# Splitting the first scan's state products into fp16 halves, and moving elementwise work to GpSimd

## The chip, the cores and the metric

The kernel runs on one core of one Trainium2 chip. The metric is the device time of the core in microseconds (us); the median of three runs of the kernel before is 708.1 us, from 706.76 to 708.39.

## The reference

The input x has 128 sequences of 64 steps with 256 features; cond is a [128, 256] vector per sequence that starts every recurrence. Four layers are added to x one after the other (residuals):

```python
x = x + L0(x)   # h_t = tanh(h_{t-1} @ Wh + x_t @ Wx + b), h_0 = cond
x = x + L1(x)   # weight modulated by cond and normalised, applied over a reshaped x
x = x + L2(x)   # GRU of 64 steps, tanh(h @ Wp + bp) in place of the state after every 4th step
x = x + L3(x)   # gated recurrence of 64 steps with sigmoid and tanh gates
```

The change is in the first of them, L0: a plain recurrence, in which h_t must be finished before h_{t+1} can begin. Results are fp32.

## The kernel before, in words

The features lie on the 128 partitions in two halves (k or f, 0 and 1), the 128 sequences are the columns. X, all 64 steps of it, stays in SBUF as fp32.

**The first scan** is the loop `for t in range(T)` that stands once on each engine. TensorE (L836 to L850) multiplies the state of step t-1 by Wh into the step's two PSUM banks (f = 0, 1), in the order k0f0, k0f1, k1f0, k1f1, and then issues `rnn_input(t + 2)`, the products of Wx with x two steps ahead, which depend on no state. All of these are fp32 products, which the trace shows as two records each. ScalarE (L459 to L474) takes tanh of the two banks into `hT` (four steps deep) and increments rnn_h[f]; from step 4 on it first waits until x plus state of step t-4 is summed. VectorE (L645 to L678) adds `hT` to X (L675, which increments x1_ready); SyncE stores the sums four steps at a time and reloads them in another layout into E, the input of L1.

**Work that fills the other engines during this scan**, its step written out by hand: VectorE finds the largest element of x (`input_peak`) and of the weights (`weight_peak`), derives powers of two from them as scales (`weight_scales`, `activation_scale`), and subtracts the high fp16 half of each of the 13 weight chunks from the fp32 weight (`weight_low`, L594, steps 25 to 37). ScalarE writes the high halves (L451, steps 24 to 36). From step 47 on VectorE multiplies E by y (`modulate`, L637), ScalarE writes the high half of the product (L456) and GpSimd the low half (L393). The last two scans already run on such fp16 halves: a product of two fp32 matrices is made of high x high, high x low and low x high.

**After the scan** the L1 products run (TensorE about 121 to 168 us), and then a second loop over the 64 steps in which the L2 and L3 recurrences run together, one step apart. W, the fp32 weights of these, lies in the second half of E, so that E's second half is loaded only after all low halves of the weights are made (L312).

The order on each engine is the order in the code; engines wait for one another by semaphores. `w0` holds Wx and Wh, `L1T` is a buffer of eight slots that L1's output comes back through after the scan.

## Time and profile before

| what | value |
|---|---|
| median of 3 runs | 708.1 us |
| the profiled execution | 707.31 us |
| its span | 705.4 us |
| TensorE busy | 694.7 us, 98% |
| VectorE, ScalarE, GpSimd busy | 509.1, 441.8, 403.7 us |
| mean granted TensorE clock | 0.996 |

```profile
## 2 busy tenths in 40 slices
PE   9999999899999999999999999999999999999995
DVE  3696755685677777777777777777777777777775
POOL 1400034752666666676666676667666666766663
PEclk9999999999999999999999999999999999999998
```

These lines cut the span into 40 slices of 17.6 us; a digit is the busy share in tenths. The first scan is the first seven slices, and there TensorE (PE) is full. VectorE (DVE) is partly busy, GpSimd (POOL) nearly idle for four of the seven.

### The profile page before, as it was taken

Reading aid. Unit: us, or ns where it says so; the run is one execution under the profiler, and the core shown is the slowest. Engines: PE = TensorE matmul, PEld = TensorE weight load, DVE = VectorE, ACT = ScalarE, POOL = GpSimd, SP = SyncE. Lnnn points to the kernel's source line nnn. Section 1 sums busy time; section 2 is a strip of 40 time slices with the busy share of each in tenths; the row PEclk is TensorE's granted clock in tenths of the full one; section 3 lists DMA queues with packets and bytes.
Section 4 is the critical chain, followed back from the end, with each engine's and each line's share of the span. In section 5 each row is a group of like instructions: output and inputs, shape, how many; then the busy total and the mean of one; then the engine's idle time right before and its main releaser. Section 6 shows DMA issues by size and latency. Waiting matters only on the chain.

```text
span 705.4 us, 25249 instructions
## 1 busy us (share of the span) xinstructions
PE 694.7 (98%) x10678; PEld 669.3 (95%) x10678; DVE 509.1 (72%) x1215; ACT 441.8 (63%) x1118; POOL 403.7 (57%) x500
## 2 busy tenths in 40 slices
PE   9999999899999999999999999999999999999995
PEld 9999999546999999999999999999999999999995
DVE  3696755685677777777777777777777777777775
ACT  2336455691666666766666676766666676666663
POOL 1400034752666666676666676667666666766663
PEclk9999999999999999999999999999999999999998
DMA  9975356355101010110101010101011010100010
GB/s 355 411 236 178 121 165 189 121 214 210 55 18 54 18 46 29 36 48 17 55 17 46 18 47 18 51 21 47 18 46 46 19 49 23 40 2 33 2 40 23
DMA packets 44304, 56.15 MB, mean 80 GB/s; under 512 B 2728, under 2 KB 36520, under 8 KB 43176
## 3 DMA queue, kind: packets, MB, share of 16 engines
q1 hardware_dynamic: 43376, 52.25, 21.2%
q10 hardware_dynamic: 816, 2.29, 1.0%
q8 instruction: 84, 1.38, 0.8%
q14 instruction: 28, 0.23, 0.1%
HBM read 29.37 MB, written 24.90 MB: 77 GB/s over the span
## 4 chain that ended last, share of the span: by engine, by line
PE 97%; POOL 1%; DMA 1%; SPq 1%; ACT 0%; DVE 0%; issue 0%; DVEq 0%; ACTq 0%; POOLq 0%
PE bank L814 97%; DMA E<-X 1%; SPq L274 1%; POOL E L393 0%; ACT outT L481 0%; POOL oh L428 0%; DVE product L637 0%; ACT E L456 0%; POOL x_lo L431 0%; ACT hT L464 0%; DVE h L736 0%; DVE X L675 0%; DVE bank L742 0%; DVE X L746 0%; DVE X L739 0%
## 5 line engine op out<-in xcount | busy, mean ns | idle before, releaser
L814 PE MATMUL bank<-x_hi,W_hi 128*128 128x128 f16 x1536 | 220.0, 219 | 2.9 <-POOL x_lo L431 2.3
L814 PE MATMUL bank<-x_hi,W_lo 128*128 128x128 f16 x1536 | 220.0, 219 | 0.0
L814 PE MATMUL bank<-h_hi,W_hi 128*128 128x128 f16 x1340 | 186.1, 219 | 0.0
L814 PE MATMUL bank<-h_hi,W_lo 128*128 128x128 f16 x1340 | 186.0, 219 | 0.0
L814 PEld LDWEIGHTS bank<-x_hi,W_hi 128*128 128x128 f16 x1536 | 150.5, 98 | 3.8 <-POOL x_lo L431 2.5
L814 PEld LDWEIGHTS bank<-x_hi,W_lo 128*128 128x128 f16 x1536 | 150.5, 98 | 0.1
L814 PE MATMUL bank<-x_lo,W_hi 128*128 128x128 f16 x1536 | 148.9, 219 | 0.0
L481 ACT ACTIVATE bank<-bank,small,undo_sum 128x128 f32<-128x128 f32 x286 | 106.3, 430 | 48.8 <-PE bank L814 48.8
L814 PEld LDWEIGHTS bank<-h_hi,W_hi 128*128 128x128 f16 x1340 | 131.4, 98 | 0.0
L814 PEld LDWEIGHTS bank<-h_hi,W_lo 128*128 128x128 f16 x1340 | 131.4, 98 | 0.0
L814 PE MATMUL bank<-h_lo,W_hi 128*128 128x128 f16 x1340 | 129.9, 219 | 0.0
L404 POOL TENSOR_TENSOR x_lo<-X,x_hi 128x256 f16<-128x256 f32 x64 | 42.9, 671 | 113.3 <-ACT x_hi L487 113.3
L814 PEld LDWEIGHTS bank<-x_lo,W_hi 128*128 128x128 f16 x1536 | 102.3, 98 | 0.0
L481 ACT ACTIVATE cT<-bank,small,undo_sum 128x128 f32<-128x128 f32 x128 | 51.6, 454 | 73.7 <-PE bank L814 73.7
L424 POOL TENSOR_TENSOR X<-X,h 128x256 f32<-128x256 f32 x64 | 61.4, 959 | 50.3 <-DVE h L723 50.3
L814 PEld LDWEIGHTS bank<-h_lo,W_hi 128*128 128x128 f16 x1340 | 88.5, 98 | 1.0
L464 ACT ACTIVATE hT<-bank,small 128x128 f32<-128x128 f32 x128 | 40.0, 364 | 62.8 <-PE bank L814 62.8
L481 ACT ACTIVATE outT<-bank,small,undo_sum 128x128 f32<-128x128 f32 x128 | 51.6, 453 | 34.2 <-PE bank L814 34.2
L814 PE MATMUL bank<-X,w 128*128 128x128 f32 x512 | 68.2, 277 | 0.0
L814 PE MATMUL bank<-hT,w 128*128 128x128 f32 x504 | 66.7, 275 | 0.3 <-ACT hT L464 0.3
L481 ACT ACTIVATE hidT<-bank,small,undo_sum 128x128 f32<-128x128 f32 x128 | 51.6, 454 | 20.9 <-PE bank L814 20.9
L814 PEld LDWEIGHTS bank<-X,w 128*128 128x128 f32 x512 | 63.0, 194 | 0.0
(105 smaller groups left out, 1335.3 us busy)
## 6 DMA issues: line engine op xcount, KB each, us to landing
l_rows<-mod SPq DMA_DIRECT2D x32, 256.0 KB, 2.0
L1T<-l_rows SPq DMA_DIRECT2D x64, 128.0 KB, 2.1
x_rows<-X SPq DMA_DIRECT2D x15, 512.0 KB, 3.4
out_x<-X SPq DMA_DIRECT2D x15, 512.0 KB, 2.6
X<-in_x SPq DMA_DIRECT2D x3, 2048.0 KB, 25.0
E<-x_rows SPq DMA_DIRECT2D x16, 256.0 KB
E<-x_rows SPq DMA_DIRECT2D x5, 512.0 KB
E<-in_w SPq DMA_DIRECT2D x1, 1792.0 KB, 16.2
```

What stands on the lines that cost most here:

```text
L274: queue.dma_start(E[at:at + 1, 1, :].rearrange("p (l b) -> p l b", b=B), X[64 * h:64 * h + 64, t, c, :]).then_inc(e_second, 16)
L404: pool.tensor_tensor(x2_lo[:, t % 2, :], flat(X[:, t, :, :]), x2_hi[:, t % 2, :], ALU.subtract).then_inc(x2_lo_ready, 1)
L424: pool.tensor_tensor(flat(X[:, t, :, :]), flat(X[:, t, :, :]), h2[:, t % 2, :], ALU.add).then_inc(x3_ready, 1)
L464: nc.scalar.activation(hT[:, t % 4, f, :], banks[t % 3 * 2 + f][:, 0:B], ACT.Tanh, bias=b0[:, f:f + 1], scale=1.0).then_inc(rnn_h[f], 1)
L481: last = nc.scalar.activation(dst[:, f * B:(f + 1) * B], bank[:, f * B:(f + 1) * B], func, bias=b[:, f:f + 1], scale=undo_sum[:, column:co ...
L814: return nc.tensor.matmul(dst, lhsT, rhs, start=start, stop=True, skip_group_check=True)
```

## The change

Steps 0 to 28 stay as they are in their products. From step 29 on:

- The product of the state with Wh is made of fp16 products. Wh is scaled by a power of two and split into `w0_hi` and `w0_lo` (VectorE, steps 11 and 12); VectorE splits each state half k as soon as its tanh is there: `h_hi` and then `h_lo`, with a wait on `h_hi` between (`state_halves`). TensorE waits for each of the four pieces.
- Wx is scaled to match (`w0x`, still fp32) and ScalarE's tanh takes a per-partition scale `undo_h` in place of the constant 1.0. The new tiles lie in slots of `L1T`.
- For 23 of the steps 34 to 59 (all but 49, 53 and 57) the sum of x and state moves from VectorE to GpSimd.
- Of the 13 low halves of weights, eight stay on VectorE, now at steps 37 to 44, and five go to GpSimd at steps 34, 36, 38, 40 and 42. GpSimd first scales those five chunks in place.
- Peaks and scales are made at other, mostly earlier steps. E times y is made at eleven steps from 46 to 59 in place of fifteen from 47 to 61; what is left is done after the scan.

```diff
+HALVES_AT = 29
+H_EXP = 15
+PEAKS = {1: ("rnn",), 5: (0, 1), 6: (2, 3), 8: (4, 5), 9: (6,), 10: (7, 8), 11: (9,), 12: (10,), 13: (11, 12)}
+W_POOL = 8
+W_LOW_DVE = {37 + c: c for c in range(W_POOL)}
+W_LOW_POOL = {34: 8, 36: 9, 38: 10, 40: 11, 42: 12}
+EY_AT = (46, 47, 48, 50, 51, 52, 54, 55, 56, 58, 59)
+EY_HI_AT = tuple(t + 1 for t in EY_AT)
+ADDS_POOL = tuple(t for t in range(34, 60) if t not in (49, 53, 57))
...
@@ gpsimd
+            pool.wait_ge(w_scaled, 1)
+            for c in range(W_POOL, CHUNKS):
+                chunk = slice(c * CW, (c + 1) * CW)
+                pool.tensor_scalar(W[:, chunk], W[:, chunk], weight_scale(c), None, ALU.mult).then_inc(w_in_place, 1)
...
+            for t in range(ADDS_POOL[0], T):
+                if t in ADDS_POOL:
+                    pool.wait_ge(xmax_ready, T // GROUP)
+                    for f in range(KC):
+                        pool.wait_ge(rnn_h[f], t + 1)
+                    pool.tensor_tensor(flat(X[:, t, :, :]), flat(X[:, t, :, :]), flat(hT[:, t % 4, :, :]), ALU.add
+                                       ).then_inc(x1_by_pool, 1)
+                if t in W_LOW_POOL:
+                    c = W_LOW_POOL[t]
+                    chunk = slice(c * CW, (c + 1) * CW)
+                    pool.wait_ge(w_hi_ready, c + 1)
+                    pool.tensor_tensor(W_lo[:, chunk], W[:, chunk], W_hi[:, chunk], ALU.subtract).then_inc(w_lo_ready, 1)
+                if t in EY_HI_AT:
+                    ey_low(EY_HI_AT.index(t))
...
@@ scalar
+                if t == HALVES_AT:
+                    act.wait_ge(w0_scaled, 1)
                 for f in range(KC):
                     act.wait_ge(rnn_sum[f], t + 1)
                     nc.scalar.activation(hT[:, t % 4, f, :], banks[t % 3 * 2 + f][:, 0:B], ACT.Tanh,
-                                         bias=b0[:, f:f + 1], scale=1.0).then_inc(rnn_h[f], 1)
+                                         bias=b0[:, f:f + 1], scale=undo_h[:, :] if t >= HALVES_AT else 1.0
+                                         ).then_inc(rnn_h[f], 1)
...
@@ vector
+            def state_halves(t):
+                for k in range(KC):
+                    at, h = slice(k * B, (k + 1) * B), hT[:, t % 4, k, :]
+                    nth = t - HALVES_AT + 2
+                    dve.wait_ge(rnn_h[k], t + 1)
+                    nc.vector.tensor_scalar(h_hi[:, at], h, 2.0 ** H_EXP, None, ALU.mult).then_inc(h_hi_ready[k], 1)
+                    dve.wait_ge(h_hi_ready[k], nth)
+                    nc.vector.scalar_tensor_tensor(h_lo[:, at], h, 2.0 ** H_EXP, h_hi[:, at], ALU.mult, ALU.subtract
+                                                   ).then_inc(h_lo_ready[k], 1)
...
+                if 15 <= t <= 20:
+                    input_peak(t - 11)
+                if t == 21:
+                    weight_scales()
+                if 22 <= t <= 27:
                     input_peak(t - 12)
...
+                if HALVES_AT - 1 <= t < T - 1:
+                    state_halves(t)
+                if t not in ADDS_POOL:
+                    dve.wait_ge(xmax_ready, t // GROUP + 1)
+                    for f in range(KC):
+                        dve.wait_ge(rnn_h[f], t + 1)
+                    nc.vector.tensor_tensor(flat(X[:, t, :, :]), flat(X[:, t, :, :]), flat(hT[:, t % 4, :, :]), ALU.add
+                                            ).then_inc(x1_by_dve, 1)
+                if t == HALVES_AT - 1:
                     share_input_peak()
+                if t == 34:
+                    activation_scale()
+                if t == 35:
+                    modulator_scaled()
+                if t == 36:
+                    gate_scales()
+                if t in W_LOW_DVE:
+                    weight_low(W_LOW_DVE[t])
+                if t == 45:
                     modulated_weight_low()
...
+                if t == T - 1:
+                    gain_scale()
+                if t in EY_AT:
+                    modulate(EY_AT.index(t))
...
@@ tensor
+            def state_product_halves(t):
+                def tile(w, k, f):
+                    return w[:, k * D + f * P:k * D + (f + 1) * P]
+
+                for k in range(KC):
+                    pe.wait_ge(h_hi_ready[k], t - HALVES_AT + 1)
+                    for f in range(KC):
+                        mm(rnn_bank(t, f), tile(w0_hi, k, f), h_hi[:, k * B:(k + 1) * B])
+                        mm(rnn_bank(t, f), tile(w0_lo, k, f), h_hi[:, k * B:(k + 1) * B])
+                for k in range(KC):
+                    pe.wait_ge(h_lo_ready[k], t - HALVES_AT + 1)
+                    for f in range(KC):
+                        last = mm(rnn_bank(t, f), tile(w0_hi, k, f), h_lo[:, k * B:(k + 1) * B])
+                        if k == KC - 1:
+                            last.then_inc(rnn_sum[f], 1)
```

## Rows read from the trace of the kernel before

**Rows 1.** The page: shares of the chain of waits that ended last.

```profile
PE 97%; POOL 1%; DMA 1%; SPq 1%; ACT 0%; DVE 0%; issue 0%; DVEq 0%; ACTq 0%; POOLq 0%
```

**Rows 2.** Stretches: length, busy of PE, PEld, DVE, ACT, POOL, clock, DMA share, GB/s.

```profile
57.00:119.00 62.00, 62.00 (x557) 62.00 (x557) 39.62 (x85) 34.79 (x93) 14.51 (x13) 1.00 0.51 155
```

**Rows 3.** Timeline, first scan: start, duration, engine, line, work, idle time before it.

```profile
61.11 0.62 ACT L464 ACTIVATE hT<-bank,small 128x128 f32<-128x128 f32 x2 [0.55 <-PE bank L814]
...
61.87 0.43 DVE L675 TENSOR_TENSOR X<-X,hT 128x256 f32<-128x256 f32 x1 [0.52 <-ACT hT L464]
61.97 1.06 PE L814 MATMUL bank<-hT,w 128*128 128x128 f32 x8
...
62.86 1.06 PE L814 MATMUL bank<-X,w 128*128 128x128 f32 x8
62.90 0.62 ACT L464 ACTIVATE hT<-bank,small 128x128 f32<-128x128 f32 x2 [0.55 <-PE bank L814]
```

**Rows 4.** Timeline of TensorE, one block of twelve fp16 products in the later scans.

```profile
300.33 0.22 PE L814 MATMUL bank<-h_hi,W_hi 128*128 128x128 f16 x1
...
301.00 0.22 PE L814 MATMUL bank<-h_hi,W_hi 128*128 128x128 f16 x1
```

**Rows 5.** Groups of ScalarE by form: count, busy us and mean ns, idle before.

```profile
L481 ACT ACTIVATE cT<-bank,small,undo_sum 128x128 f32<-128x128 f32 x128 | 51.6, 454 | 73.7 <-PE bank L814 73.7
...
L464 ACT ACTIVATE hT<-bank,small 128x128 f32<-128x128 f32 x128 | 40.0, 364 | 62.8 <-PE bank L814 62.8
```

**Rows 6.** Timeline of TensorE, ScalarE, VectorE: fp16 products, tanh and its reader.

```profile
303.73 0.39 PE L814 MATMUL bank<-rh_lo,W_hi 128*128 128x128 f16 x4
...
304.16 0.81 ACT L481 ACTIVATE cT<-bank,small,undo_sum 128x128 f32<-128x128 f32 x2 [1.15 <-PE bank L814]
...
305.00 0.43 DVE L778 TENSOR_TENSOR bank<-bank,cT 128x256 f32<-128x256 f32 x1 [0.58 <-ACT cT L481]
```

**Rows 7.** Groups of VectorE by form, as rows 5.

```profile
L727 DVE TENSOR_TENSOR h_lo<-h,h_hi 128x256 f16<-128x256 f32 x126 | 53.5, 425 | 4.4
L798 DVE SCALAR_TENSOR_TENSOR mem_h<-bank,bm_s,hidT 128x128 f32<-128x128 f32 x128 | 38.6, 343 | 3.3 <-ACT hidT L481 3.3
...
L700 DVE TENSOR_SCALAR h_hi<-small,scale 128x256 f16<-128x256 f32 x2 | 0.6, 346 | 0.0
...
L547 DVE TENSOR_SCALAR norm_r<-norm_v 128x256 int32<-128x256 int32 x1 | 0.3, 293 | 0.0
...
L556 DVE TENSOR_SCALAR top<-top 128x1 f32<-128x1 f32 x2 | 0.3, 153 | 0.1
```

**Rows 8.** Timeline of VectorE: two instructions without a wait between them.

```profile
303.66 0.42 DVE L727 TENSOR_TENSOR h_lo<-h,h_hi 128x256 f16<-128x256 f32 x1
304.00 0.41 DVE L773 SCALAR_TENSOR_TENSOR keep<-bank,p_state 128x256 f32<-128x256 f32 x1
```

**Rows 9.** Chain of waits, behind the first scan: start, duration, what.

```profile
125.08 4.70 DMA E<-X
...
134.63 0.05 issue
```

**Rows 10.** Timeline of VectorE, then of GpSimd, near the end of the span.

```profile
695.87 0.42 DVE L727 TENSOR_TENSOR h_lo<-h,h_hi 128x256 f16<-128x256 f32 x1
696.22 0.82 DVE L769 TENSOR_SCALAR h<-h,undo 128x256 f32<-128x256 f32 x1
...
695.92 0.95 POOL L419 TENSOR_TENSOR X<-X,h 128x256 f32<-128x256 f32 x1
```

**Rows 11.** Timeline of VectorE and of GpSimd in the first scan.

```profile
27.92 0.82 DVE L675 TENSOR_TENSOR X<-X,hT 128x256 f32<-128x256 f32 x1 [0.17 <-ACT hT L464]
...
27.73 0.73 POOL L380 TENSOR_TENSOR norm_r<-norm_r,norm_q 128x256 f32<-128x256 f32 x1
```

**Rows 12.** Instructions of GpSimd on tile X, ns min/median/max; then its E group.

```profile
L399 POOL TENSOR_TENSOR X<-X,L1T x64: 718/732/922, 161.0 to 670.6; 128x256 f32<-128x256 f32 x64
...
L393 POOL TENSOR_TENSOR E<-product,E 128x512 f16<-128x512 f32 x32 | 37.1, 1168 | 33.1 <-ACT E L456 33.0
```

More of the change, by code:

```diff
@@ L81, in build_kernel @@
         L1T = sb("L1T", [P, SLOTS, KC * B])
+        w0_hi = L1T[:, 0, :].bitcast(F16)
+        w0_lo = L1T[:, 1, :].bitcast(F16)
+        w0x = L1T[:, 2:4, :].rearrange("p k d -> p (k d)")
+        h_hi = L1T[:, 4, :].bitcast(F16)[:, 0:KC * B]
+        h_lo = L1T[:, 4, :].bitcast(F16)[:, KC * B:]
+        undo_h = sb("undo_h", [P, 1])
+        scale_x = sb("scale_x", [P, 1])
         xmax = sb("xmax", [P, T // GROUP])
@@ L149, in build_kernel @@
         rnn_h = [sem(f"rnn_h{f}") for f in range(KC)]
-        x1_ready = sem("x1_ready")
+        h_hi_ready = [sem(f"h_hi_ready{k}") for k in range(KC)]
+        h_lo_ready = [sem(f"h_lo_ready{k}") for k in range(KC)]
+        w0_peaked = sem("w0_peaked")
+        w0_peak_shared = sem("w0_peak_shared")
+        w0_scaled = sem("w0_scaled")
+        w0_hi_ready = sem("w0_hi_ready")
+        w0_lo_ready = sem("w0_lo_ready")
+        w0x_ready = sem("w0x_ready")
+        x1_by_dve = sem("x1_by_dve")
+        x1_by_pool = sem("x1_by_pool")
         x1_stored = [sem(f"x1_stored{i}") for i in range(4)]
@@ L168, in build_kernel @@
         w_scaled = sem("w_scaled")
+        w_in_place = sem("w_in_place")
         scales_ready = sem("scales_ready")
@@ L228, in build_kernel, with adds_pool, wait_x1 @@
         stored = sem("stored")
+        def adds_pool(count):
+            return sum(t < count for t in ADDS_POOL)
+        def wait_x1(queue, count):
+            queue.wait_ge(x1_by_dve, count - adds_pool(count))
+            if adds_pool(count):
+                queue.wait_ge(x1_by_pool, adds_pool(count))
         def chunk_of(t):
@@ L270, in copy_rows @@
             t = T - GROUP + j
-            queue.wait_ge(x1_ready, t + 1)
+            wait_x1(queue, t + 1)
             for h in range(2):
@@ L302, in store_x1 @@
             def store_x1(first, count, done):
-                sp.wait_ge(x1_ready, first + count)
+                wait_x1(sp, first + count)
                 sp.dma_start(x1_t[:, KC * first:KC * (first + count), :],
@@ L394, in _ @@
                                    ).then_inc(ey_lo_ready, 1)
+            for t in range(ADDS_POOL[0], T):
[12 more added lines that the diff above has]
+                    ey_low(EY_HI_AT.index(t))
+            for i in range(len(EY_HI_AT), 2 * NG):
+                ey_low(i)
             def residual_two(t):
@@ L450, in weight_high @@
                 chunk = slice(c * CW, (c + 1) * CW)
-                nc.scalar.activation(W_hi[:, chunk], W[:, chunk], ACT.Copy, scale=weight_scale(c)
+                if c >= W_POOL:
+                    act.wait_ge(w_in_place, c - W_POOL + 1)
+                nc.scalar.activation(W_hi[:, chunk], W[:, chunk], ACT.Copy, scale=weight_scale(c) if c < W_POOL else 1.0
                                      ).then_inc(w_hi_ready, 1)
@@ L565, in weight_peak @@
             def weight_peak(c):
+                if c == "rnn":
+                    dve.wait_ge(wh_loaded, 16)
+                    nc.vector.tensor_reduce(peak[:, W0P:W0P + 1], w0[:, 1, :, :].rearrange("p k d -> p (k d)"), AX,
+                                            ALU.max, apply_absolute_value=True).then_inc(w0_peaked, 1)
+                    return
                 if c == 0:
@@ L672, in _ @@
-                dve.wait_ge(xmax_ready, t // GROUP + 1)
-                for f in range(KC):
-                    dve.wait_ge(rnn_h[f], t + 1)
-                nc.vector.tensor_tensor(flat(X[:, t, :, :]), flat(X[:, t, :, :]), flat(hT[:, t % 4, :, :]), ALU.add
-                                        ).then_inc(x1_ready, 1)
-                if EY_AT <= t < EY_AT + 15:
-                    modulate(t - EY_AT)
+                for c in PEAKS.get(t, ()):
+                    weight_peak(c)
+                if t == 11:
+                    rnn_weight_high()
@@ L689, in evacuate @@
                                         ).then_inc(mod_ready, 1)
-            for i in range(15, NG + RINGS):
+            for i in range(len(EY_AT), NG + RINGS):
                 modulate(i)
@@ L835, in _, with state_product @@
             pe.wait_ge(wh_loaded, 16)
-            for t in range(T):
+            def state_product(t):
                 for k in range(KC):
@@ L846, in _ @@
                             last.then_inc(rnn_sum[f], 1)
+            def state_product_halves(t):
[12 more added lines that the diff above has]
+                            last.then_inc(rnn_sum[f], 1)
+            for t in range(T):
+                if t < HALVES_AT:
+                    state_product(t)
+                else:
+                    if t == HALVES_AT:
+                        pe.wait_ge(w0_lo_ready, 1)
+                    state_product_halves(t)
+                if t == HALVES_AT - 2:
+                    pe.wait_ge(w0x_ready, 1)
                 if t == 0:
```

70 lines of the change are left out of this document (43 added, 27 removed).

## The prediction

> **What bounds the kernel now.** I read the page first, then the chain of waits, the stretches, and the timeline of two steps. The chain is TensorE for 97% [rows 1], and from 57 to 119 us TensorE is busy for all 62 us at a granted clock of 1.00 [rows 2]. The timeline shows why: the state's eight fp32 records take 62.86 - 61.97 = 0.89 us, the eight of x the same, and a step is 62.90 - 61.11 = 1.79 us [rows 3]. A step is nothing but TensorE's 16 records. The loop through the tanh has slack, because the products of x two steps ahead run while ScalarE works: VectorE's sum is late by nothing that anyone waits for.
>
> So two limits apply to a step: TensorE's work, and the loop from one state's sum to the next. The change shortens the first and puts VectorE into the second.
>
> **TensorE's work.** Twelve fp16 products take 301.00 - 300.33 = 0.67 us [rows 4] in place of 0.89. A step would need 0.89 + 0.67 = 1.56 us, 0.22 less. Over the 35 steps 29 to 63 that is 7.8 us, if nothing else becomes the limit. It is the most that this change can bring.
>
> **The loop.** I count from the issue of the product that completes bank 0 (the last but one of twelve) to the same product of the next step:
> - To the tanh: four fp16 records begin at 303.73, 0.056 apart (0.67/12), the last at 303.90, and the tanh starts at 304.16: 0.26 us [rows 6].
> - The tanh: 0.36 us with a constant scale, 0.45 in the groups whose scale is a tile, as `undo_h` is [rows 5]. I take 0.45; a pair takes 0.81, so the second one ends 0.36 later [rows 6].
> - To VectorE: 304.97 to 305.00, 0.03 [rows 6].
> - `h_hi` of half 0, 128 columns: 256 columns with constants took 293 ns, one column 153 [rows 7]; half of the difference gives 0.22. Bounds: 0.15 (one column) and 0.34 (the 128-column form that reads PSUM).
> - The wait on its own result: 4.4 us over 126, 0.035 [rows 7].
> - `h_lo` of half 0: `h_hi` of half 1 stands behind it in the queue and starts when `h_lo` has read its columns. For 256 columns that spacing is 0.34 [rows 8]; 128 columns less at about 1.07 ns ((425 - 153)/255, rows 7) leaves 0.21.
> - `h_hi` of half 1: 0.22; its tanh is ready before (0.26 + 0.45 + 0.36 + 0.03 = 1.10, against 1.205). Again a wait of 0.035.
> - `h_lo` of half 1: 425 ns less 0.137 is 0.29 [rows 7].
> - To TensorE: 0.05, by the only such gap behind another engine in these rows [rows 9]. The product that completes bank 0 is issued at once.
>
> 0.26 + 0.45 + 0.03 + 0.22 + 0.035 + 0.21 + 0.22 + 0.035 + 0.29 + 0.05 = 1.80 us. That is above 1.56 and just above 1.79. With the low bounds (0.36 for the tanh, 0.15 for the high halves) it is 1.57; with PSUM's price for all of VectorE's forms (0.34 in place of 0.22 twice and of 0.29) it is 2.09. The middle rests on the forms nearest in kind, so I take 1.80. The whole gain on TensorE is then given back: a step costs 0.01 us more, and TensorE stands idle for 0.24 us of it. VectorE has room: its four pieces hold it for about 0.9 us, and a sum, a `weight_low` or a `modulate` behind them ends before the next tanh.
>
> **GpSimd against VectorE.** From step 34 on GpSimd does fp32 work from SBUF in each step, and VectorE's pieces now read SBUF on the loop. The trace of before shows what happens when these meet. A scaling of 256 columns on VectorE, issued at 696.22 while GpSimd was at a sum, took 0.82 us; the nearest undisturbed row is 346 ns [rows 7, 10]. It began 0.47 late, at 696.69, 0.18 before GpSimd's end at 696.87. VectorE's sum at 27.92, issued 0.19 behind a GpSimd instruction, took 0.82 in place of 0.425, so it began at 28.32, 0.14 before GpSimd's end [rows 11]. The other way round, GpSimd's sum at 695.92 took 0.95 where the undisturbed one takes 0.73 [rows 10, 12]: it waited until VectorE, started at 695.87, had read its 256 columns, 0.27 us. So whoever comes first has it, and the other waits until about 0.16 before the end.
>
> The Trainium skill states this as a lock (SBUF — State Buffer, section "Who interferes with whom"): a VectorE instruction in a two-port mode or with two SBUF inputs contends with a GpSimd instruction reading SBUF, and the later one is fully blocked. By that rule both `h_hi` and `h_lo` are exposed; the trace agrees with its 0.82 us in place of 0.35.
>
> Now one step, in the times of the loop. The tanh of half 1 ends at 1.07. GpSimd's sum has two waits on tanh and starts some 0.13 later, as VectorE's does behind the same waits (61.73 to 61.87) [rows 3]: 1.20. `h_hi` of half 1 is issued at 1.205. This is a race. If `h_hi` is first, it reads until 1.275, GpSimd runs from there to 2.00, and `h_lo` of half 1, due at 1.46, begins at 2.00 - 0.16 = 1.84: 0.38 late, a step of 2.18. If GpSimd is first, `h_hi` begins at 1.20 + 0.73 - 0.16 = 1.77 or a little less: 0.52 late, a step of 2.31. I take the first as a shade likelier, since GpSimd has three wait instructions ahead of its sum.
>
> - 11 steps have GpSimd's sum alone: 2.18 - 1.79 = 0.39 each, 4.3 us.
> - 12 steps have a second GpSimd instruction of 1.17 us [rows 12] behind it (a weight's low half in 34, 36, 38, 40, 42; the low half of a product in 47, 48, 51, 52, 55, 56, 59). It runs 2.00 to 3.16 and reads to 3.00; the next `h_hi` of half 0 is due at 2.18 + 0.74 = 2.92. So 0.08 more: 0.47 each, 5.7 us.
> - Steps 49, 53, 57 and 60 have the product's low half alone, but VectorE's sum beside it: the GpSimd instruction starts behind that sum at about 1.94 and reads to 2.94, where the next `h_hi` is due at 1.80 + 0.74 = 2.54: 0.40 each and 0.01 for the loop, 1.7 us.
> - The other 8 steps (29 to 33, 61 to 63): 0.01 each, 0.1 us.
> - Once each: the peak of x on VectorE in step 28 (about 0.9 us of small instructions behind the four pieces and a sum) makes step 29 late by about 0.4. The scales in step 34, seven or eight dependent small instructions of 0.153 plus a wait [rows 7], some 1.5 us behind a VectorE that is free at 2.05, are 0.6 late; those of step 35 0.2. Together 1.2 us.
>
> Sum: 4.3 + 5.7 + 1.7 + 0.1 + 1.2 = 13.0 us.
>
> **What costs nothing.** The earlier peaks and the halves of Wh stand in steps in which VectorE had room; at most two peaks and a sum, under the step's 1.79. The five scalings in place on GpSimd (steps 22 to 27) hold VectorE's sums back by up to their own length, but ScalarE asks for a sum only four steps later; VectorE has made it up about when step 28's pieces are due. If not, a few tenths are lost once. E's second half waits for the low halves until step 44; SyncE's queue then holds the load of four steps and one store, and has 15 steps to catch up. Behind the scan nine E products remain where five did. Four more go into the gap before the reload lands at 129.78 (125.08 + 4.70, rows 9): from step 63's end, five low halves of 1.17 on GpSimd are 5.8 us and the gap is about 7. Without this cover one product would cost about 1.2 us.
>
> So everything behind the scan moves by 13.0 us. The profiled execution took 707.3 us (span 705.4 and 1.9 around it) and becomes 720.3; the median of the runs shown is 0.8 above it: 721.
>
> **The rivals.**
> - *GpSimd wins the race.* `h_hi` of half 1 waits (0.52 each), and then `h_lo` of half 1, due at 1.98, finds the second GpSimd instruction issued at about 1.86: it begins at 1.86 + 1.17 - 0.16 = 2.87, 0.89 late. 11 x 0.53 + 12 x 1.42 + 3.0 for the rest = 25.8 us: 734. For it: the race is within 0.1 us, and it may fall either way from step to step. Against: three waits.
> - *No exclusion for such short instructions.* They slip between GpSimd's accesses. The loop alone counts: 35 x 0.01 and 1.2 once, 709.5. Against it speak the rows above, though these are of 256 columns.
> - *Faster.* The loop is shorter than I count, since a 128-column piece may cost little over a one-column one and the tanh may keep 0.36. The gain begins where the loop falls below 1.79 us, and GpSimd must come after the last piece. At 1.57 it is 35 x 0.22 = 7.7 us, 700.4. For it: two of ten terms have such low bounds. Against: both must hold at once, and the exclusion must be absent.
> - *Longer pieces.* At 2.09 a step, without exclusion, 35 x 0.30 = 10.5 and 1.2: 720; with exclusion above 730.
>
> **How the numbers follow.** The forecast of 721 and its neighbourhood (714 to 727): 0.45. GpSimd first, wholly or with long pieces (727 to 738): 0.22. Partial exclusion (710.5 to 714): 0.08. Loop alone (706 to 710.2): 0.12. Faster: 0.13. A measurement can tell 0.3%, 2.1 us, from no change. Faster by more 0.13, within it 0.12, slower 0.75. The range from 706.5 to 735 leaves out most of the faster case and the far end of the slow one.
>
> **What would show it.** After: steps 29 to 33 about 1.80 us apart with TensorE idle some 0.24 in each, released by VectorE's `h_lo`; steps from 34 with a sum on GpSimd at about 2.2; `h_lo` with a mean well over its shortest, at 0.65 to 0.7 us where GpSimd's sum runs, or `h_hi` at 0.74 (the first rival); GpSimd's sum at 0.73 to 0.8. TensorE's share of busy time falls. Steps of 1.56 us, or `h_lo` always at 0.29, would make the prediction wrong; so would a stretch from 134.7 on that is longer or shorter than before.

## The result and the profile after

The changed kernel takes 728.85 us (median of 6 runs, 726.69 to 730.98) against 707.6 us before (6 runs, 706.38 to 708.39): a ratio of 1.030, 95% interval 1.0283 to 1.0317. It is slower by 21 us, where 13 were forecast. The profiled execution is the fastest of its six, 726.69 us with a span of 724.9 against 705.4, so the trace accounts for 19.5 us of the difference.

First the page: busy times, then the shares of the chain of waits.

```profile
PE 698.1 (96%) x10818; PEld 660.8 (91%) x10818; DVE 548.8 (76%) x1338; ACT 447.6 (62%) x1118; POOL 435.5 (60%) x534
...
PE 86%; DVE 8%; ACT 2%; POOL 1%; issue 1%; DMA 1%; SPq 0%; ACTq 0%; DVEq 0%
```

TensorE held 97% of the chain [rows 1]; now it holds 86%, and VectorE has 8%, ScalarE 2%. The bound of the first scan has moved from TensorE's work to the loop. Where that happens is read from stretches between tanh starts (length; busy time of PE, PEld, DVE, ACT, POOL with instruction counts; clock, DMA share, GB/s):

```profile
67.00:77.60 10.60, 10.21 (x114) 8.76 (x113) 8.23 (x40) 7.12 (x16) 0.37 (x1) 1.00 0.34 101
77.60:85.80 8.20, 4.06 (x42) 3.21 (x42) 7.76 (x12) 2.22 (x5) 7.39 (x8) 1.00 0.42 128
```

TensorE was busy for all of 62 us [rows 2], at a granted clock of 1.00, and the clock is still 1.00 in both: none of this is the clock. From 77.60 to 85.80 TensorE works for half of the time, and VectorE (7.76 of 8.20) and GpSimd (7.39) are both full: that is the worst place. The tanh of step 28 starts at 59.40 (before: 59.33), that of step 63 at 141.92 (before: 121.53). So the scan has grown by 20.3 us. What lies behind it takes 583.0 us in place of 583.9.

One undisturbed step, in the timelines of VectorE, ScalarE and TensorE (start, duration, engine, line, work, idle time before it and its releaser). The last row is TensorE's from 67.66 to 67.70 alone:

```profile
66.57 0.23 DVE L672 TENSOR_SCALAR L1T<-hT 128x128 f16<-128x128 f32 x1 [0.55 <-ACT hT L530]
66.83 0.29 DVE L674 SCALAR_TENSOR_TENSOR L1T<-hT,L1T 128x128 f16<-128x128 f32 x1
67.04 0.22 DVE L672 TENSOR_SCALAR L1T<-hT 128x128 f16<-128x128 f32 x1
67.30 0.29 DVE L674 SCALAR_TENSOR_TENSOR L1T<-hT,L1T 128x128 f16<-128x128 f32 x1
...
66.08 0.81 ACT L530 ACTIVATE hT<-bank,small,undo_h 128x128 f32<-128x128 f32 x2 [0.48 <-DVE X L783]
...
67.99 0.80 ACT L530 ACTIVATE hT<-bank,small,undo_h 128x128 f32<-128x128 f32 x2 [0.49 <-DVE X L783]
...
67.44 0.44 PE L936 MATMUL bank<-L1T 128*128 128x128 f16 x5
```

The line numbers are those of the changed kernel: L672 makes `h_hi`, L674 `h_lo`, L530 is the tanh, L443 GpSimd's sum, L783 VectorE's. The step is 67.99 - 66.08 = 1.91 us, and the four pieces stand as the prediction placed them: 0.26, 0.21 and 0.26 apart, the last 0.29 long. The products of TensorE are 0.056 apart, so the fifth of the five that begin at 67.44, which completes bank 0, begins at 67.66. For the tanh the profile names VectorE's sum (L783) as releaser, which comes last in time, but the tanh waits for the sum of four steps earlier; step 34 to 35 has no sum on VectorE and is 1.90 us all the same. TensorE's waits in such a step don't show in its busy time, since the records of its products overlap. From 66.86 to 67.78 stand twelve products that need 0.67, so 0.25 of these 0.92 us are waits, near the 0.24 that the prediction had named as a sign.

The same four pieces in step 39, with GpSimd's sum beside them, from the timelines of VectorE and GpSimd:

```profile
86.77 0.22 DVE L672 TENSOR_SCALAR L1T<-hT 128x128 f16<-128x128 f32 x1
87.03 0.70 DVE L674 SCALAR_TENSOR_TENSOR L1T<-hT,L1T 128x128 f16<-128x128 f32 x1
...
86.79 0.79 POOL L443 TENSOR_TENSOR X<-X,hT 128x256 f32<-128x256 f32 x1 [1.78 <-ACT hT L530]
```

`h_hi` of half 1 is issued at 86.77, the sum at 86.79: `h_hi` keeps its 0.22. The sum takes 0.79 in place of 0.73 [rows 12], and `h_lo`, due at 87.03, ends at 87.73, 0.41 late, 0.15 behind GpSimd's end. The step is 2.30. This is the exclusion that rows 10 and 11 of before show for longer instructions.

**The ledger of the scan.** Spacing of tanh starts from step 28 to step 63, against 62.20 us before: 34 steps of 1.787 and the last, which has no x behind its state, of about 1.45. A step is named by the tanh it begins with, so a meeting in step 40 can lengthen the spacing after 41. The forecast's column is the prediction's own sum, put into the same parts.

| part | steps | each, us | sum, us | forecast, us |
|---|---|---|---|---|
| the loop | 35 | 1.90 - 1.787 | 4.0 | 0.35 |
| `h_lo` of half 1 behind GpSimd's sum | 13 | 2.30 - 1.90 | 5.2 | see below |
| both engines at a weight's low half | 2 (after 41 and 43) | 3.03 - 1.90 | 2.3 | see below |
| VectorE's sum beside E's low half | 4 | 0.80, 1.08, 0.80, 0.36 | 3.0 | see below |
| these three together | | | 10.5 | 9.2 |
| GpSimd's backlog in 34 to 38 | 2 | 3.79 and 4.41 less 1.90 | 4.4 | 2.1 |
| scalings in place against pieces of 28 and 29 | 2 | 0.30, 0.69 | 1.0 | 0 |
| peak of x | 1 | | 0 | 0.4 |
| scales | 2 | 0.08, 0.03 | 0.1 | 0.8 |
| the last step, which has no x behind it | 1 | 0.3 | 0.3 | 0 |
| sum | | | 20.3 | 12.9 |

### The profile page after: what moved, and what is told of

It is laid out like the page before. It is cut to its first block, busy times and chain, and to the rows that moved or that the text cites. A ratio compares the mean times of both kernels' runs of the same rounds, so it can differ in the third digit from the quotient of the medians.

```text
span 724.9 us, 25709 instructions
## 1 busy us (share of the span) xinstructions
PE 698.1 (96%) x10818; PEld 660.8 (91%) x10818; DVE 548.8 (76%) x1338; ACT 447.6 (62%) x1118; POOL 435.5 (60%) x534
## 4 chain that ended last, share of the span: by engine, by line
PE 86%; DVE 8%; ACT 2%; POOL 1%; issue 1%; DMA 1%; SPq 0%; ACTq 0%; DVEq 0%
PE bank L936 86%; DVE L1T L674 3%; DVE L1T L672 2%; ACT hT L530 2%; POOL E L435 1%; DVE X L783 1%; DMA X<-in_x 1%; DVE W_lo L698 1%; ACT outT L548 0%; DVE product L747 0%; SPq L331 0%; POOL oh L487 0%; ACT E L517 0%; POOL x_lo L490 0%; DVE bank L722 0%
## 5 line engine op out<-in xcount | busy, mean ns | idle before, releaser
L483 POOL TENSOR_TENSOR X<-X,h 128x256 f32<-128x256 f32 x64 | 61.3, 958 | 50.1 <-DVE h L845 50.1
L872 DVE SCALAR_TENSOR_TENSOR bank<-outT,bank 128x256 f32<-128x256 f32 x63 | 26.9, 427 | 48.1 <-ACT bank L548 48.1
L478 POOL TENSOR_TENSOR X<-X,h 128x256 f32<-128x256 f32 x63 | 60.4, 958 | 3.1 <-DVE h L841 3.0
L480 POOL TENSOR_SCALAR X<-X,undo 128x256 f32<-128x256 f32 x63 | 58.1, 922 | 6.2
L849 DVE TENSOR_TENSOR h_lo<-h,h_hi 128x256 f16<-128x256 f32 x126 | 53.5, 425 | 4.3
```

The costliest lines, as they stand in the source:

```text
L478: pool.tensor_tensor(x, x, h3[:, u % 2, :], ALU.add).then_inc(x4_sum, 1)
L480: pool.tensor_scalar(x, x, undo[:, SA:SA + 1], None, ALU.mult).then_inc(x4_ready, 1)
L483: pool.tensor_tensor(flat(X[:, t, :, :]), flat(X[:, t, :, :]), h2[:, t % 2, :], ALU.add).then_inc(x3_ready, 1)
L849: nc.vector.tensor_tensor(dst, whole, hi, ALU.subtract).then_inc(ready, 1)
L872: nc.vector.scalar_tensor_tensor(om, outT[:, :], 1.0, mT, ALU.subtract, ALU.mult).then_inc(om_ready, 1)
```

## The experiments

Ten kernels were run. "Before" stands at 706.1 to 707.9 us beside each.

**1. The halves alone.** All sums and all thirteen low halves of weights stay on VectorE.

```
-W_POOL = 8
-W_LOW_DVE = {37 + c: c for c in range(W_POOL)}
-W_LOW_POOL = {34: 8, 36: 9, 38: 10, 40: 11, 42: 12}
-ADDS_POOL = tuple(t for t in range(34, 60) if t not in (49, 53, 57))
+W_POOL = CHUNKS
+W_LOW_DVE = {t: c for c, t in enumerate((30, 31, 32, 33, 37, 38, 39, 40, 41, 42, 43, 44, 45))}
+W_LOW_POOL = {}
+ADDS_POOL = ()
```

> The changed kernel with every sum of x plus state and all thirteen low halves of weights on VectorE again; GpSimd keeps only the low halves of the E products (steps 47 to 60). Theory A (exclusion between GpSimd and VectorE makes most of the loss, the longer loop some of it): steps 29 to 46 are 1.90 us apart throughout, as steps 31 to 35 of the changed kernel were, none at 2.30 and no pile-up around step 38; in steps 47 to 60 VectorE's sum meets GpSimd's low half of a product and some steps take about 2.7 us. Sum: 35 x 0.11 + 0.3 for the last step + up to 11 x 0.8 = 4 to 13 us above before, 712 to 721 us. Rival (the loop through VectorE itself stretches to 2.30 with the work queued on VectorE): the steps from 34 on stay at 2.2 to 2.3 us or grow, since VectorE now has more to do, and the time stays at 728 or above.

Measured: 721.78 us (4 runs, 720.15 to 723.92), ratio 1.020 (1.0176 to 1.0231), against 1.030 for the whole change. That is just above the 712 to 721 expected. The steps from 37 to 45 are all 1.90 to 1.93 apart, and neither the 2.30 nor the long steps 37 and 38 are there. Here is one, from the timeline of VectorE:

```profile
82.72 0.22 DVE L672 TENSOR_SCALAR L1T<-hT 128x128 f16<-128x128 f32 x1
...
83.98 0.75 DVE L698 SCALAR_TENSOR_TENSOR W_lo<-E,scale,W_hi 128x512 f16<-128x512 f32 x1
84.64 0.22 DVE L672 TENSOR_SCALAR L1T<-hT 128x128 f16<-128x128 f32 x1
```

From one `h_hi` of half 0 to the next are 84.64 - 82.72 = 1.92 us. VectorE has no idle time in it, so its own queue sets this pace, 0.02 above the 1.89 to 1.91 of the steps in which it has less to do (after 29, 47 and 49). So even with GpSimd idle the steps are longer than before's 1.79, and what GpSimd took over VectorE could have done at nearly the same pace. It isn't all profit: behind the scales the steps after 35 and 36 are 2.27 and 2.28, the steps with an E product, where VectorE's sum now always stands beside GpSimd's low half, are 2.2 to 3.1 us apart, 8.2 us over 1.90 in eleven steps, and step 28 took 3.73: VectorE had waited 5.0 us for a GpSimd all-reduce and came to step 28's pieces late. Of the 14 us over before the loop is only about 4.

**2. GpSimd begins later.** Its sums start at step 39, its low halves stand in 39, 40, 42, 44 and 45.

```
-W_LOW_POOL = {34: 8, 36: 9, 38: 10, 40: 11, 42: 12}
-ADDS_POOL = tuple(t for t in range(34, 60) if t not in (49, 53, 57))
+W_LOW_POOL = {39: 8, 40: 9, 42: 10, 44: 11, 45: 12}
+ADDS_POOL = tuple(t for t in range(39, 60) if t not in (49, 53, 57))
```

> The changed kernel, but GpSimd's sums begin at step 39 in place of 34 (VectorE makes those of 34 to 38) and its five weight halves move to steps 39, 40, 42, 44, 45. Theory A (GpSimd comes late, at 77.6 us, out of the gap of 6.9 us behind its all-reduce, and works off five steps in one go, against which steps 38 and 39 stall): the two steps of 3.8 and 4.4 us vanish, 4.4 us are gained, and 5 x 0.4 are saved in steps 34 to 38 only as far as they had been paid there; about 724 us. Rival (the low halves of weights, of both engines in the same steps, cause the pile-up): the long steps only move to 40 to 45 and the time stays at 728.

Measured: 728.7 us (one run). The long steps after 37 and 38 are gone (1.91 and 1.92), so the backlog made them. But new long ones come, as the rival had it, and the time stays where it gave it: 3.87 after step 40, 3.88 after 45, 3.95 after 48. All three lie ahead of the one stretch of the scan with a lower granted clock (0.50 for some 3.4 us from 110 on). The timelines of VectorE and of GpSimd at the first of them:

```profile
83.68 1.64 DVE L698 SCALAR_TENSOR_TENSOR W_lo<-E,scale,W_hi 128x512 f16<-128x512 f32 x1
85.25 0.74 DVE L672 TENSOR_SCALAR L1T<-hT 128x128 f16<-128x128 f32 x1
86.03 1.14 DVE L674 SCALAR_TENSOR_TENSOR L1T<-hT,L1T 128x128 f16<-128x128 f32 x1
...
83.58 1.20 POOL L449 TENSOR_TENSOR W_lo<-E,W_hi 128x512 f16<-128x512 f32 x1
```

VectorE's weight half, 0.74 alone, is issued at 83.68, 0.10 behind GpSimd's, and takes 1.64. It passes the delay to the next `h_hi` (0.74), beside which GpSimd's next sum stands (85.12), and `h_lo` meets the next weight half (1.14, behind GpSimd's at 85.87). The backlog was a real cause, but what it cost is not saved by a later start: the same instructions meet in other steps.

**3. GpSimd's sum behind the last piece.**

```
                     for f in range(KC):
                         pool.wait_ge(rnn_h[f], t + 1)
+                    pool.wait_ge(h_lo_ready[1], t - HALVES_AT + 2)
```

> The changed kernel with one wait more: GpSimd's sum also waits for the last piece of the state (h_lo of half 1). Theory A (exclusion, who comes first has the memory side): in steps with GpSimd's sum alone h_lo of half 1 falls from 0.70 to 0.29 us and the step from 2.30 to 1.90; where a second GpSimd instruction follows, that one now reaches into the next step's pieces and the step is 2.5 to 2.9 us. The two about cancel: 722 to 732 us. Rival (VectorE's piece is slow for a reason of its own, such as the tile that it shares with TensorE's reads): h_lo keeps 0.70 us in the steps with a sum alone.

Measured: 734.28 us (one run), 5.4 above the change and outside the 722 to 732 expected. Timelines of VectorE and GpSimd in two steps with a sum alone:

```profile
100.67 0.29 DVE L675 SCALAR_TENSOR_TENSOR L1T<-hT,L1T 128x128 f16<-128x128 f32 x1
...
101.84 0.45 DVE L673 TENSOR_SCALAR L1T<-hT 128x128 f16<-128x128 f32 x1 [0.22 <-ACT hT L531]
...
101.13 1.08 POOL L444 TENSOR_TENSOR X<-X,hT 128x256 f32<-128x256 f32 x1 [1.04 <-DVE L1T L675]
```

These rows lie at a granted clock of 1.00. `h_lo` is 0.29 again, so it was the sum in the same step that held it. But the sum is now itself held behind VectorE's weight half (1.08), ends at 102.21, and meets the next `h_hi`, which takes 0.45. The step is 2.12. Where a second GpSimd instruction stands, steps of up to 3.9 appear. Delaying GpSimd moves the meeting; it doesn't take it away.

How much of the 5.4 us is this, the run doesn't show. From step 42 to 50, at a clock of 1.00 throughout, it takes 19.98 us where the change takes 18.72, and from 56 to 60 10.42 against 9.20. But TensorE's granted clock is 0.50 (1.2 GHz, the lower of its two levels) in four stretches of the scan, some 18 us in all. The first is from 83.9 to 90.6, behind 3.07 us in which TensorE was busy for 1.31. In the change the clock is 1.00 throughout steps 28 to 63.

**4. The tanh with a constant scale.** The constant is not the scale that Wh has, so the tanh sees other values; the instructions are otherwise the same.

```
-  scale=undo_h[:, :] if t >= HALVES_AT else 1.0
+  scale=2.0 ** -29 if t >= HALVES_AT else 1.0
```

> The changed kernel with the tanh's scale a constant in place of a per-partition tile. If my price for the tile is right (0.09 us on each tanh, one of them on the loop), the tanh takes 0.36 and steps 31 to 35 go from 1.90 to 1.81 us; over 35 steps 3.2 us, 725.5 us. Since half 1's tanh also ends earlier, GpSimd's sum is released 0.2 us earlier against pieces only 0.09 earlier, and may win the race in each step: then h_hi of half 1 is the one stretched (0.7 us), steps with a sum alone go to about 2.3 and those with a second GpSimd instruction to over 3, and the time stays at or above 729. Rival (the tile's price is hidden): steps 31 to 35 stay at 1.90.

Measured: 734.3 us (one run). The loop does shrink: the tanh takes 0.364, and undisturbed steps are 1.81 apart (68.01 to 69.82 to 71.63) in place of 1.90. That is all of the 0.09. Yet the kernel is 5.5 us slower, because the race falls the other way:

```profile
87.11 0.75 DVE L672 TENSOR_SCALAR L1T<-hT 128x128 f16<-128x128 f32 x1
...
90.46 1.14 DVE L674 SCALAR_TENSOR_TENSOR L1T<-hT,L1T 128x128 f16<-128x128 f32 x1
...
87.03 0.74 POOL L443 TENSOR_TENSOR X<-X,hT 128x256 f32<-128x256 f32 x1 [1.96 <-ACT hT L530]
...
90.31 1.15 POOL L449 TENSOR_TENSOR W_lo<-E,W_hi 128x512 f16<-128x512 f32 x1
```

GpSimd starts at 87.03, 0.08 ahead of `h_hi` of half 1, which takes 0.75; in the next step GpSimd's weight half holds `h_lo` as well (1.14). Steps with a sum alone are 2.33 apart, with a second instruction 3.17. That is the prediction's first rival, with its 2.31 and 3.20, made real by 0.09 us in the tanh. TensorE's clock was granted at 0.50 from 81.35 to 88.25, behind a stretch in which TensorE was busy for 2.27 of 4.28 us; that does not explain the loss. From step 40 on the clock is 1.00, as in the change, and there the scan takes 60.19 us in place of 53.81.

**5 and 6. Other data, and no reads.** Both stand on experiment 1, where no sum is on GpSimd. In steps 34 to 45 GpSimd does, behind the same waits on the tanh, something that no one needs: in one a product of two tiles that nobody else touches, in the other only a memset of such a tile.

```
+                if 34 <= t < 46:
+                    for f in range(KC):
+                        pool.wait_ge(rnn_h[f], t + 1)
+                    pool.tensor_tensor(other[:, 256:512], other[:, 0:256], other[:, 0:256], ALU.mult)
...
+                    pool.memset(other[:, 0:768], 1.0)
```

> The kernel with the halves alone (e1), plus in steps 34 to 45 one GpSimd product of 256 fp32 columns on a tile that nobody else uses, released by the same tanh as the sum in the changed kernel. Nobody waits for it. Theory A (GpSimd's reading of SBUF shuts VectorE's pieces out, whatever the data): h_lo of half 1 takes about 0.7 us in place of 0.29 in these twelve steps, and they go from 1.92 to 2.3 us; 4 to 5 us above e1, whose steps 35 and 36 were 2.27. Rival (the pieces suffered from the sum's own data, X and hT, or from the waits on GpSimd's result): pieces at 0.29, steps as in e1.

> As e6_other_reads, with a memset of 768 fp32 columns in place of the product: GpSimd writes SBUF and reads none. If only reading shuts VectorE out of its two-input form, h_lo stays at 0.29 us; h_hi, the scaling with one input, may still wait, if it needs the write side too (then 0.3 to 0.7 us when it is issued during the memset). Steps at 1.92 us in the first case, up to 2.3 in the second. Rival (any GpSimd work slows VectorE): both pieces are stretched as in e6_other_reads.

Measured: 727.51 and 727.88 us (one run each), 5.7 and 6.1 above experiment 1. These totals hold other differences too (step 28 takes 3.25 and 1.83 in place of 3.73), so the steps are what counts: from 37 to 45 they are 2.35 and 2.45 apart, where experiment 1 has 1.92, all at a granted clock of 1.00. The product, timelines of VectorE and GpSimd in two places:

```profile
75.63 0.58 DVE L684 SCALAR_TENSOR_TENSOR L1T<-hT,L1T 128x128 f16<-128x128 f32 x1
...
82.97 0.65 DVE L682 TENSOR_SCALAR L1T<-hT 128x128 f16<-128x128 f32 x1
...
75.44 0.62 POOL L446 TENSOR_TENSOR L1T<-L1T 128x256 f32<-128x256 f32 x1 [1.74 <-ACT hT L540]
...
82.92 0.61 POOL L446 TENSOR_TENSOR L1T<-L1T 128x256 f32<-128x256 f32 x1 [1.74 <-ACT hT L540]
```

The memset:

```profile
79.80 0.77 DVE L682 TENSOR_SCALAR L1T<-hT 128x128 f16<-128x128 f32 x1
80.60 0.29 DVE L684 SCALAR_TENSOR_TENSOR L1T<-hT,L1T 128x128 f16<-128x128 f32 x1
...
79.75 0.74 POOL L446 MEMSET L1T<- 128x768 f32 x1 [2.18 <-ACT hT L540]
```

The product came ahead of `h_hi` here, so it is `h_hi` that is held in 37 to 45 (0.65) and `h_lo` only where the product starts beside it (0.58 at 75.63); the expectation had named `h_lo` in all. Data have nothing to do with it: the engines exclude each other over data that they don't share. With a memset, which reads nothing, one `h_hi` is held in each of the twelve steps (0.74 to 0.87). So GpSimd's writes are enough to stop the scaling, which has one input from SBUF. For the form with two inputs the memset shows nothing: `h_lo` keeps its 0.29, but in none of the twelve steps was it issued while the memset ran. One starts some 0.15 us ahead of it; the next stands in the queue behind the held `h_hi` and starts when the memset is over (80.60, where the memset ends at 80.49). Whether writes alone stop it stays open. And the recorded starts don't decide a race to 0.05 us: in two steps `h_hi` is recorded 0.05 and 0.04 ahead of the memset (73.87 and 73.92, 76.80 and 76.84) and is held all the same.

The Trainium skill distinguishes the two forms (SBUF — State Buffer, section "Who interferes with whom"): two SBUF inputs contend with a GpSimd instruction that reads, not with one that only writes, and the forms in a two-port mode contend with GpSimd. The traces agree as far as they go: 0.65 and 0.77 for `h_hi`, 0.58 for `h_lo` beside the product. No run here shows a form with two SBUF inputs beside a GpSimd instruction that only writes.

The change's own trace shows what GpSimd doesn't hold. VectorE's product of E has one input in SBUF and one in PSUM. Here is one, from the timelines of VectorE and GpSimd, beside GpSimd's low half of the product made one step earlier:

```profile
107.49 0.68 DVE L747 TENSOR_TENSOR product<-E,bank 128x512 f32<-128x512 f32 x1
...
107.38 1.21 POOL L435 TENSOR_TENSOR E<-product,E 128x512 f16<-128x512 f32 x1
```

It lies wholly inside GpSimd's instruction and takes 0.68, as it does with GpSimd idle (0.68 at 105.19). The weight half, of the same size and with both inputs in SBUF, takes 1.64 in that place (at 89.95, behind GpSimd's at 89.84), for 0.74 alone.

**7. Without the first all-reduce.** GpSimd doesn't share w0's peak; a fixed 0.3 stands in its place, so the scale of Wh is not taken from the data.

```
-            pool.wait_ge(w0_peaked, 1)
-            pool.partition_all_reduce(peak_all[:, W0P:], peak[:, W0P:], P, bass.bass_isa.ReduceOp.max
-                                      ).then_inc(w0_peak_shared, 1)
```

> The changed kernel without its first all-reduce on GpSimd (the one for Wh's peak; a fixed peak of 0.3 is used). Theory: each change between an all-reduce and elementwise work costs GpSimd 6 to 10 us. Without the first, its Newton steps begin at 25.5 us in place of 28.7, the second all-reduce comes some 3 to 7 us earlier, VectorE does not wait 2.9 us for it in step 21, and the five scalings in place (56.8 to 64.5 us) end before the pieces of steps 28 and 29, which gives back 0.3 + 0.7 us; the pile-up in steps 37 to 39 stays, since the last all-reduce (70.4) and the gap of 6.9 us behind it are as before. About 727.5 us. Rival (the gaps belong to the instruction that follows, not to the change of kind): the Newton steps start no earlier than 28.7.

Measured: 727.85 us (one run), 1.0 below the change, within what single runs of it differ by. GpSimd's own waits in the change show what was being tested (waited for: us in all, times, longest):

```profile
POOL norm_q L411 <- issue: 9.9, 1, 9.9
POOL peak_all L423 <- issue: 9.6, 1, 9.6
POOL peak_all L404 <- issue: 8.7, 1, 8.7
POOL E L428 <- issue: 7.7, 1, 7.7
POOL X L443 <- issue: 6.9, 1, 6.9
...
POOL peak_all L430 <- issue: 5.8, 1, 5.8
```

Each time GpSimd goes from an elementwise instruction to an all-reduce or back, 5.8 to 9.9 us pass in which it waits for nothing that the profile shows. The change has three all-reduces with elementwise work between them, and so six such turns. The kernel before has two all-reduces in a row: one turn of 5.8 us ahead of `peak_all`, and one behind them that a wait for ScalarE covers. In this experiment the Newton steps start at 25.59 in place of 28.71, and the all-reduce of the weights' peaks at 42.99 in place of 48.68: two turns fewer. Yet GpSimd's first sum starts at 75.04 in place of 77.62 only, since the later turns remain, and one of them grew from 7.7 to 9.9. The long steps are now one, 4.64 us after step 36, and the scan from step 28 to 63 is 0.6 us shorter. So the turns of the first all-reduce go with it, and GpSimd's work moves forward, by less than they had cost. What a turn consists of is not shown. The expectation, that little of the time would come back, held.

What the late GpSimd meets in the change, from the timelines of VectorE and GpSimd:

```profile
78.45 1.15 DVE L674 SCALAR_TENSOR_TENSOR L1T<-hT,L1T 128x128 f16<-128x128 f32 x1
79.52 0.74 DVE L672 TENSOR_SCALAR L1T<-hT 128x128 f16<-128x128 f32 x1
...
80.94 1.65 DVE L698 SCALAR_TENSOR_TENSOR W_lo<-E,scale,W_hi 128x512 f16<-128x512 f32 x1
...
77.62 0.72 POOL L443 TENSOR_TENSOR X<-X,hT 128x256 f32<-128x256 f32 x1 [6.89 <-issue]
...
79.42 1.45 POOL L443 TENSOR_TENSOR X<-X,hT 128x256 f32<-128x256 f32 x2
```

GpSimd has eight instructions to do for steps 34 to 38, and works them off without a gap until 85.01. VectorE's pieces from 78.45 on are issued while one of them runs, so they wait in turn: three of the four in this step where elsewhere it is one (`h_lo` at 80.30 takes 0.72), and the weight half behind them too (1.65).

**8. Only the sums on GpSimd.** The kernel before, with the sums of eleven steps (46 to 59 but 49, 53 and 57) on GpSimd.

```
+ADDS_POOL = tuple(t for t in range(46, 60) if t not in (49, 53, 57))
```

> The kernel before with only the sums of steps 46 to 59 (but 49, 53, 57) moved to GpSimd, the state's products left in fp32. Theory A (GpSimd's work costs time only through VectorE's pieces on the loop): all steps stay at 1.79 us, since nothing on the loop is on VectorE, and the time is within 1.5 us of before. Rival (GpSimd itself falls behind: 0.73 + 1.17 = 1.9 us a step is more than 1.79, and ScalarE waits for a sum four steps back): steps of 1.9 us or more from about 50 on, 1 to 3 us slower.

Measured: 707.64 us (one run; 707.87 before beside it), steps of 1.78 to 1.79. The instructions on tile X of GpSimd, and the stretch of the scan:

```profile
L412 POOL TENSOR_TENSOR X<-X,hT x11: 722/727/729, 91.9 to 115.1; 128x256 f32<-128x256 f32 x11
```

```profile
57.00:119.00 62.00, 62.00 (x558) 62.00 (x557) 34.93 (x76) 34.77 (x93) 21.95 (x24) 1.00 0.51 155
```

TensorE is busy for all 62 us. Moving these sums to GpSimd costs nothing as long as VectorE isn't in the loop.

**9 and 10. The other operand in halves.** The loop forbids a gain from splitting the state. But x is known many steps ahead. These two are the kernel before, with x and Wx in fp16 halves from step 27 on and the state's products in fp32: ScalarE makes x's high half five steps ahead, VectorE the low half four steps ahead.

```
+                    for f in range(KC):
+                        for k in range(KC):
+                            mm(rnn_bank(t, f), wx_hi[:, at], x_half(t, 0)[:, cols], k == 0)
+                            mm(rnn_bank(t, f), wx_lo[:, at], x_half(t, 0)[:, cols])
+                            mm(rnn_bank(t, f), wx_hi[:, at], x_half(t, 1)[:, cols])
```

> The kernel before, with x split into fp16 halves (unscaled, ScalarE the high and VectorE the low half, four steps ahead) in place of the state, from step 27 on: twelve fp16 products for x, the state's products stay fp32, nothing is added to the loop. If the gain that the change aimed at (0.22 us a step of TensorE's work) is real and was lost only through the loop: steps 25 to 61 fall from 1.79 to 1.56 us, 37 x 0.22 = 8.2 us, 700 us. Rival (the loop or VectorE, with 0.34 us more in each step, becomes the limit): steps stay at 1.7 to 1.8 us and the time within 3 us of before.

Measured: 703.16 us (5 runs, 701.27 to 704.66), ratio 0.9946 (0.9925 to 0.9967). The steps are 1.61 to 1.62 apart in place of the expected 1.56, but for 2.57 after 46 and 2.28 after 61: there VectorE's scales and ScalarE's issue of loads stand ahead of work that was once covered by 1.79 us. The tenth kernel spreads the scales over steps 44, 45, 46 and 63, and moves ScalarE's loads and the E products' last steps.

```
-SCALAR_LOADS = {58: 13, 61: 14}
+SCALAR_LOADS = {59: 13, 62: 14}
-EY_AT, EY_HI_AT = 47, (48, 49, 50, 51, 52, 53, 54, 55, 56, 57, 59, 60, 62)
+EY_AT, EY_HI_AT = 47, (48, 49, 50, 51, 52, 53, 54, 55, 56, 57, 58, 60, 61)
...
+                if t == 45:
+                    modulator_scaled()
+                if t == 46:
+                    gate_scales()
+                if t == T - 1:
+                    gain_scale()
```

> v1 with two stalls taken out: the scales of the activations spread over steps 44, 45, 46 and 63 on VectorE (v1 lost 0.95 us between steps 46 and 47 behind one block of 3.4 us), and ScalarE's two loads one step later, 59 and 62 (v1 lost 0.65 us between steps 61 and 62 waiting for a store). If these two are what was lost, steps 25 to 61 are 1.62 us throughout and the time is 703.2 - 1.6 = 701.6 us; the remaining 0.06 us per step over my 1.56 is TensorE's own. Rival (the reload of E behind the scan does not move up with it): the scan ends 1.6 us earlier, and the time stays at 703.

Measured: 700.75 us (5 runs, 699.15 to 700.97), ratio 0.9905 (0.9887 to 0.9922): 7 us below before (1%, and clear of what the runs differ by) and 28 below the change. The stretch of the scan, then one step in TensorE's timeline:

```profile
57.00:112.00 55.00, 55.00 (x684) 54.60 (x682) 51.45 (x115) 44.14 (x124) 15.46 (x13) 1.00 0.54 166
```

```profile
66.67 1.11 PE L860 MATMUL bank<-hT,w 128*128 128x128 f32 x8
67.62 0.83 PE L860 MATMUL bank<-L1T 128*128 128x128 f16 x12
68.29 1.11 PE L860 MATMUL bank<-hT,w 128*128 128x128 f32 x8
```

TensorE is full again: 55.00 of 55.00. The fp16 block takes 68.29 - 67.62 = 0.67, as in rows 4; the fp32 block 67.62 - 66.67 = 0.95, where rows 3 have 0.89. Steps 25 to 61 are all 1.61 to 1.62.

## Why the prediction came out as it did

**TensorE's work, 1.56 us a step and 7.8 us at most: not reached, as forecast.** No step of the change comes near 1.56. The bound itself was 0.06 too low: the ninth and tenth kernels show that 1.62 is what such a mix of blocks takes when nothing else binds.

**The loop, 1.80: the mechanism stood, the size missed.** It is 1.90, and over 35 steps that is 4.0 us where 0.35 were counted: the largest single error. By term, as predicted and as measured in the step from 66.08: tanh and the way to VectorE 0.48 and 0.49; `h_hi` with its wait 0.255 and 0.26; `h_lo` to the next `h_hi` 0.21 and 0.21; `h_hi` 0.255 and 0.26; `h_lo` 0.29 and 0.29; to the completing product 0.05 and 67.66 - 67.59 = 0.07; from it to the tanh 0.26 and 67.99 - 67.66 = 0.33. VectorE's terms, taken from other forms in rows 7 and 8, held within 0.01. The two at TensorE's edges were too small. For the first there is a reason in the rows: from `h_hi` of half 1, ready at 67.26, seven products in a row lead to the completing one, 67.32 + 6 x 0.056 = 67.66, so TensorE is not free at once, as the prediction had it, when `h_lo` is ready at 67.59. Why 0.33 and not the 0.26 of rows 6 stays open; in rows 6 the tanh waits for the last product of its block, here for the last but one, and 0.27 from the last would fit both. An error of 0.10 on a sum of ten terms is small; that it is counted 35 times is what matters. And with the loop put only 0.01 above the step of before, whether the halves alone would cost or gain hung on errors of this size.

**GpSimd against VectorE: right in kind, in the order of the race and nearly in size.** `h_hi` first, by 0.02; `h_lo` 0.41 late against 0.38. That the order came out as forecast is in good part luck. The prediction's own times put the sum 0.005 ahead of `h_hi`, its rows give 0.14 for a term that it took as 0.13, which turns even that, and in experiment 4 a change of 0.09 us turned the order. The 18 sum steps from 39 on and the four with E's low half alone cost 10.5 us against 9.2. But two of its terms were off in opposite ways. The second instruction was to cost 0.08 in each of 12 steps. Seven E steps paid nothing: the longer loop leaves the next `h_hi` 0.1 later, and VectorE's product, with an input in PSUM, is not held by GpSimd's low half. Two weight steps (40, 42) paid 0.73 more than a sum step, because VectorE's own weight half waits behind GpSimd's and takes 1.64; the prediction spoke of VectorE's room in the loop, and not of this instruction meeting GpSimd's. VectorE's sum beside E's low half took 1.42 where 1.7 us in all had been taken for the four steps and 2.8 with the sums of 50, 54 and 58; they cost 3.0.

**Steps 34 to 38: this step of the prediction failed.** It put GpSimd's work in the steps in which the code has it. GpSimd comes to its first sum at 77.62, in step 37, after turns of 5.8 to 9.9 us, and works off eight instructions: 4.4 us where 2.1 were counted. The profile of before had the sign, 5.8 us of "issue" ahead of an all-reduce, and the change adds a third all-reduce and puts elementwise work between all three; I didn't read GpSimd's waits.

**What costs nothing: half wrong.** The scalings in place on GpSimd were placed in steps 22 to 27; they ran from 56.78 to 64.52, through steps 26 to 30, and took `h_lo` and `h_hi` of steps 28 and 29 with them (1.0 us). The cover behind the scan did hold: 583.0 us against 583.9.

**Once each.** The peak of x in step 28 and the scales of 34 and 35 were put at 1.2 us; the scales cost 0.1, and the peak nothing: `h_hi` of step 29 is issued at 62.09 on time, 0.49 behind its tanh. What made step 29 long were the scalings.

**The rivals.** "Faster" fell with the loop: even with GpSimd away (experiment 1) it is 1.90. "No exclusion" fell with every row of `h_lo` at 0.70, and experiments 5 and 6 show the exclusion without shared data. "GpSimd wins the race" didn't happen in the change, but experiment 4 turned it on, at the step times that the rival gave. The change's 728.85 lies nearer to that rival's 734 than to the 721, and outside the neighbourhood of 714 to 727 that was to carry the forecast, but for other reasons than that rival's: the loop and the backlog.

**The balance.** The span grew by 19.5 us where 13.0 were summed. The 6.5 us are 3.65 of the loop, 1.3 of the meetings from step 39 on, 2.3 of the backlog and 0.2 of the one-offs, less 0.9 behind the scan. The median lies 2.2 above the profiled execution, where 0.8 were allowed; its runs spread over 4.3 us, those of before over 2.0.

## What to carry to other kernels

Before an engine is made faster, count the whole loop through the other engines: work that depends on the step before is worth splitting only if the split fits into the loop's slack, and the operand that is known ahead (x here) can be split without lengthening the loop, which gave 7 us here. Work given to GpSimd is not free for VectorE: while one of its instructions runs, the pieces on VectorE's critical path that read only SBUF wait for its end (an instruction with one input in PSUM did not), and moving GpSimd's work in time only moved the meeting. And look where an engine's instructions will really stand, not where the code writes them; GpSimd's turns between all-reduces and elementwise work took 6 to 10 us each. Compare the granted clock, too, before a run's time is read as the price of its edit.

## What the hardware did that I had not expected

- A memset on GpSimd, which reads nothing, holds VectorE's scaling (0.77 for 0.22).
- A VectorE instruction with one input in SBUF and one in PSUM runs beside GpSimd's and keeps its 0.68 us, where one with both in SBUF takes 1.64 in place of 0.74.
- GpSimd idles 5.8 to 9.9 us at each change between an all-reduce and elementwise work, up to 12.1 in experiment 1.
- A scale that is a tile costs the tanh 0.09 us (0.454 against 0.364), and taking it away made the kernel slower, because a race of 0.02 us turned.
- fp32 blocks between fp16 blocks take 0.95 us where fp32 blocks alone take 0.89; twelve fp16 products keep their 0.67.
